# Blank rows written in long runs per partition, and a unit's rows loaded four to a partition

## The edit

The filling of `sent_rows` takes its zeros from `q1`, which is zeroed in the setup, as 13,312 B per partition, so that a partition writes one unbroken run of 26 rows (`(p a)` in place of `(a p)`). The filling of `sent_to` becomes one transfer, 1,040 B per partition. The first writing of `q1` (`diag1` of entry 0) waits for the filling; the first `shift1` no longer does. In `experts`, row 4p+q of a unit goes to partition p in place of row 128q+p, and the load of its numbers counts on a semaphore of its own, for which the scatter alone waits.

```diff
-BLANKS, BLANK_ROWS = 10, ROWS_ALL // 1280
+BLANKS, BLANK_W = 10, ROWS_ALL // 1280 * D
...
-            step(e.iota(no_row.bitcast(I32), [[128, ROWS_ALL // 128]], base=2 * B * T, channel_multiplier=1))
+            step(e.iota(no_row.bitcast(I32), [[1, ROWS_ALL // 128]], base=2 * B * T, channel_multiplier=ROWS_ALL // 128))
...
                 elif kind in ("diag1", "diag3"):          # GpSimd, and the same on ScalarE
                     e.wait_ge(slots_ready, DIAG_AT[u])
+                    if kind == "diag1" and m == 0:
+                        e.wait_ge(blanked, 16 * (BLANKS + 1))
...
                 if step_at == BLANK_STEP:                  # ScalarE
                     e.wait_ge(setup_pool, NPOOL)
-                    rows_by, to_by = (v.rearrange("(a p) d -> p a d", p=128) for v in (sent_rows, sent_to))
+                    zeros = q1[:, :, :, :].rearrange("p g h t -> p (g h t)").bitcast(F32)
+                    by = sent_rows.rearrange("(p a) d -> p (a d)", p=128)
                     for i in range(BLANKS):
-                        some = slice(i * BLANK_ROWS, (i + 1) * BLANK_ROWS)
-                        e.dma_start(rows_by[:, some, :], mx1[:, 0, :].unsqueeze(1).broadcast_to([128, BLANK_ROWS, D])).then_inc(blanked, 16)
-                        e.dma_start(to_by[:, some, :], no_row[:, some].unsqueeze(2).bitcast(U32),
-                                    allow_slow_non_contiguous=True).then_inc(blanked, 16)
+                        e.dma_start(by[:, i * BLANK_W:(i + 1) * BLANK_W], zeros[:, 0:BLANK_W]).then_inc(blanked, 16)
+                    e.dma_start(sent_to.rearrange("(p a) o -> p (a o)", p=128), no_row.bitcast(U32)).then_inc(blanked, 16)
...
                     if i > 0:                              # VectorE, negmax
                         e.wait_ge(ring_ready, AT[SHIFT13[i - 1]] + 1)
-                    if i == 0:
-                        e.wait_ge(blanked, 16 * 2 * BLANKS)
...
+        to_loaded = [sem(f"to_loaded{s}") for s in range(NB)]
...
                 def load_h(u):                             # SyncE, experts
                     row = e.value_load(units[0:1, 0, u:u + 1], min_val=0, max_val=E * B * T)
-                    e.dma_start(h_in[:, u % NB, :, :], sent_rows[bass.ds(row, TT), :].rearrange("(q p) d -> p q d", p=128)).then_inc(h_loaded[u % NB], 16)
-                    e.dma_start(to_in[:, u % NB, :].unsqueeze(2), sent_to[bass.ds(row, TT), :].rearrange("(q p) d -> p q d", p=128),
-                                allow_slow_non_contiguous=True).then_inc(h_loaded[u % NB], 16)
+                    e.dma_start(h_in[:, u % NB, :, :], sent_rows[bass.ds(row, TT), :].rearrange("(p q) d -> p q d", p=128)).then_inc(h_loaded[u % NB], 16)
+                    e.dma_start(to_in[:, u % NB, :], sent_to[bass.ds(row, TT), :].rearrange("(p q) o -> p (q o)", p=128)).then_inc(to_loaded[u % NB], 16)
...
-                    e.wait_ge(h_loaded[u % NB], 32 * (u // NB + 1))     # GpSimd, the scatter
+                    e.wait_ge(to_loaded[u % NB], 16 * (u // NB + 1))
...
-                    e.wait_ge(h_loaded[u % NB], 32 * (u // NB + 1))     # TensorE, turn_h
+                    e.wait_ge(h_loaded[u % NB], 16 * (u // NB + 1))
```

More of the change, by code:

```diff
@@ L263 @@
 ROWS_ALL = E * B * T + TT
-BLANKS, BLANK_ROWS = 10, ROWS_ALL // 1280
+BLANKS, BLANK_W = 10, ROWS_ALL // 1280 * D
 BLANK_STEP = next(i for i, s in enumerate(STEPS) if s[0]) + 2
-assert BLANKS * BLANK_ROWS * 128 == ROWS_ALL
+assert BLANKS * BLANK_W * 128 == ROWS_ALL * D and BLANK_W <= G1 * 4 * T
 def build(nc, a, out):
```

## The computation

```python
def reference(x, ctx_1024, _lenS2, ...):
    x = x + _L0_xattn_ref(_layernorm(x, axis=-1), ctx_1024, ...)      # 8 heads of 64
    x = x + _L0_ffn_ref(_layernorm(x, axis=-1), ...)                  # ternary weights, relu squared
    x = x + _L1_xattn_ref(_layernorm(x, axis=-1), ctx_1024, ctx_1024, _lenS2, ...)   # 16 heads of 8
    x = x + _L1_ffn_ref(_layernorm(x, axis=-1), ...)                  # causal attention, then the experts:

def _token_moe(h, gate_W, gate_b, exp_W1, exp_b1, exp_W2, exp_b2):
    logits = flat @ gate_W + gate_b
    top_v, top_i = jax.lax.top_k(logits, TOP_K)          # 2 of 8 experts
    w = jax.nn.softmax(top_v, axis=-1)
    w_full = w_full.at[jnp.arange(N)[:, None], top_i].add(w)
    for e in range(NUM_EXPERTS):
        mid = jax.nn.gelu(flat @ exp_W1[e] + exp_b1[e], approximate=False)
        out = out + w_full[:, e:e + 1] * (mid @ exp_W2[e] + exp_b2[e])
    return out
```

## The kernel as it stood

| what | value |
|---|---|
| median of 3 runs | 4874.91 us (4874.06 to 4880.92) |
| the profiled execution's own time | 4865.17 us |
| its span | 4863.4 us |
| busy: TensorE, VectorE, ScalarE, GpSimd | 4311.5, 2802.9, 2467.2, 1437.5 us |
| DMA | 136,851 packets, 95.54 MB |
| mean granted clock of TensorE | 0.959 of full speed |

### Its profile

The page is one execution under the profiler, slowest core; times in us unless marked ns, Lnnn a source line. Parts: engine busy times, 40 slices in busy tenths (PEclk is TensorE's granted clock), DMA queues, the critical chain, the costliest instruction groups (busy, mean ns, idle before and its releaser), DMA issues. The chain is left out here.

```text
span 4863.4 us, 70438 instructions
## 1 busy us (share of the span) xinstructions
PE 4311.5 (89%) x26802; PEld 2725.0 (56%) x26802; DVE 2802.9 (58%) x5658; ACT 2467.2 (51%) x4857; POOL 1437.5 (30%) x1342
## 2 busy tenths in 40 slices
PE   4089999999999999999999999999999999989375
PEld 2056565656565565656565656656565656554264
DVE  4025647566665656575666657575747566546255
ACT  1033655555555646555555546464555555465264
POOL 1044041423223241414232232414142423310233
PEclk9599999999999999999999999999999999998687
DMA  2900000000000000000000000000000000000155
GB/s 70 116 1 9 1 4 6 5 8 5 8 5 8 5 8 4 9 2 4 8 5 8 5 8 5 8 5 8 2 4 8 5 8 4 1 4 2 53 181 175
DMA packets 136851, 95.54 MB, mean 20 GB/s; under 512 B 53666, under 2 KB 117826, under 8 KB 136514
## 3 DMA queue, kind: packets, MB, share of 16 engines
q1 hardware_dynamic: 56578, 57.29, 3.7%
q10 hardware_dynamic: 72320, 21.37, 3.5%
q0 software_dynamic: 7616, 12.37, 0.8%
HBM read 35.26 MB, written 31.62 MB: 14 GB/s over the span
## 5 line engine op out<-in xcount | busy, mean ns | idle before, releaser
L973 ACT ACTIVATE probs<-st 123x512 f32<-123x512 f32 (+2 forms) x2688 | 1505.0, 601 | 1237.7 <-PE st L712 662.9
L1238 DVE TENSOR_REDUCE mpart<-rg 128x1 f32<-128x400 f32 (+1 forms) x3072 | 1613.7, 568 | 534.6 <-PE rg L810 281.8
L563 POOL TENSOR_TENSOR prob_sum<-prob_sum,probs 123x1024 f32<-123x1024 f32 (+1 forms) x384 | 931.5, 2426 | 1191.9 <-ACT probs L973 1164.9
L812 PE MATMUL rg<-k,q 128*128 128x400 f32 (+1 forms) x2048 | 738.5, 406 | 101.2 <-POOL q L600 33.6
L812 PEld LDWEIGHTS rg<-k,q 128*128 128x128 f32 x2048 | 383.5, 191 | 377.5 <-DVE mpart L1238 123.6
L716 PE MATMUL st<-q,k 128*123 128x512 f32 (+1 forms) x1664 | 543.6, 407 | 1.4 <-ACT q L1051 1.1
L707 PE MATMUL st<-q_hi,ctx_hi 128*123 128x512 f32 (+1 forms) x832 | 397.6, 478 | 146.6 <-ACT probs L973 139.8
L753 PE MATMUL av<-probs,v 123*9 123x256 f32 (+1 forms) x6656 | 516.0, 381 | 0.0
L748 PE MATMUL av<-probs,v 123*64 123x256 f32 (+1 forms) x3328 | 451.5, 392 | 0.0
L585 POOL TENSOR_TENSOR veps<-mv,eps 128x2 f32<-128x2 f32 x96 | 18.7, 195 | 1329.2 <-DVE mv L1155 1327.7
L810 PE MATMUL rg<-ctx_hi,q_hi 128*128 128x400 f32 (+1 forms) x1024 | 395.6, 415 | 5.8 <-ACT v L1010 3.0
(11 more groups left out here) (277 smaller groups left out, 6229.7 us busy)
## 6 DMA issues: line engine op xcount, KB each, us to landing
w_now<-w SPq DMA_DIRECT2D x46, 512.0 KB, 3.8
sent_rows<-mx ACTq DMA_DIRECT2D x10, 1664.0 KB, 22.0
scratch<-in_ctx SPq DMA_DIRECT2D x16, 799.5 KB
h_in<-sent_rows SPq DMA_DIRECT2D x23, 256.0 KB, 2.8
w_raw<-y_rows SPq DMA_DIRECT2D x16, 256.0 KB, 5.6
x_in<-in_x SPq DMA_DIRECT2D x16, 128.0 KB, 4.8
x_keep<-xr SPq DMA_DIRECT2D x16, 128.0 KB, 1.7
w_raw<-in_w ACTq DMA_DIRECT2D x4, 512.0 KB, 7.3
```

The costliest lines, as they stand in the source:

```text
L563: e.tensor_tensor(prob_sum[0:n, g, :], prob_sum[0:n, g, :], probs[0:n, s % 2, :], ALU.add).then_inc(sum_done, 1)
L812: mm(o, q1[:, g, h, qs], k1[:, g, cols], start=True, stop=True).then_inc(ring_ready, 1)
L973: e.activation(probs[0:n, s % 2, half * 512:(half + 1) * 512], st[0:n, k % 3, :], ACT.Exp, scale=SCALE0 if layer == "s0" else SCALE1).then ...
L1238: e.tensor_reduce(held[:, hq, part:part + 1], bank[:, 0:MXW[part]], AX.X, ALU.max).then_inc(ring_dve, 1)
```

## Measured

Change in run time: -3.1%.

| | before | after |
|---|---|---|
| median | 4876.2 us (4874.06 to 4880.92, 4 runs) | 4722.58 us (4721.43 to 4726.22, 4 runs) |
| span of the profiled execution | 4863.4 us | 4719.7 us |
| DMA packets, bytes | 136,851, 95.54 MB | 53,891, 95.54 MB |

The ratio is 0.9685, with a 95% interval of 0.9668 to 0.9702: 153.6 us less by the medians, 143.7 us less between the two profiled executions. The profiled execution of before was itself some 10 us faster than the timed ones.

The account below looks back on a forecast made before the run. The prediction took ScalarE's stall in issuing the filling, with TensorE waiting for its exponentials, as bounding the start, and waits for loads in `experts`; 140 + 6 + 10 = 156 us less gave 4719 us, range 4695 to 4765.

Parts of the forecast that it names:

- the stand of 146 us: Near the start, ScalarE issuing the filling of both arrays goes 146.43 us without work, all on the path; some 140 us return.
- 11 issues take about 5 us: Filling after the change: 11 issues with 128 long runs each take about 5 us, and ScalarE goes on while data moves.
- the transfers' own length: Filling near the start: the stall is the time the transfers themselves take, 17.04 MB in about 147 us, some 116 GB/s.
- The rival with long runs cut into many pieces: Filling: the queue still fills and half the stall stays, kernel near 4790 us; no separate chance given.
- The new wait ahead of the first writing of `q1`: Comes near 315 us after the change; even at 116 GB/s the filling ends near 240 us, so it costs nothing.
- At the start of `experts` 6 us: The first load of numbers takes 15.07 us on the chain, weight conversion waiting behind it; 6 us of it come back.
- the landing of the weights as the floor: Start of `experts`: only 6 us of the 15.07 us are taken back, since the weights have to land too.
- In the loop 10 us: Later in `experts`, TensorE waits 28.6 us in 12 times for the numbers; about 10 us less after the change.
- two reasons given: `experts` loop, for about 10 us less: TensorE needs the rows alone, issued before the numbers, and in a quarter of the pieces.
- A quarter of the pieces: `experts` loop: the rows TensorE needs come in a quarter of the pieces, one reason for the about 10 us less.

## Review

### Why the prediction was right

**The main cause.** The time fell because ScalarE no longer stands for 146.43 us in the issue of the filling, with TensorE waiting 139.8 us for its next exponential; it stands 18.29 us, and TensorE waits 11.7. The larger part of that stand was the 33,280 single words of 4 B, 0.13 MB, and not the 17 MB of zeros. With only the words put back the stand is 135.11 us and the kernel takes 0.9963 of the time of before, that is, nearly the whole gain is gone; with only the 512 B rows put back it is 65.45 us, and the kernel takes 0.9828. Words moved by themselves take about 110 us. Rows of 512 B by themselves end 69 us after the first issue, runs of 13 KB for the most part after 43 us. In the kernel before, words and rows lay in one queue and took about 155 us together (90 to 245 us), less than 110 + 69, so by these durations some 24 us of the two ran beside each other. The two parts put back one by one add 164 us to the stand, and both together 128; such an overlap would work that way, but how much of these 36 us it makes isn't shown.

**Point by point.**

- The prediction put the stand of 146 us wholly on the path, and gave 140 us back. The mechanism was right, the size a little high: 128.0 us. The term that failed is "11 issues take about 5 us". It was taken from the first issue of before, 0.43 us into an empty queue, and they took 18.29 us. (That first issue was also misread as 1,664 rows in 13 blocks: a transfer is 1,664 KB, which is 3,328 rows in 26 blocks of 128. The 5 us don't change by it.) With 20 transfers of half the length the same bytes took 34.28 us to issue while moving as fast, so the stand hangs on the number of transfers or runs, not on the bytes alone. On average an issue took 1.63 to 1.66 us, but single ones took 0.40 to 5.43 us, so that it is no fixed price; a queue with limited room is not excluded. The sum should have had a higher price for an issue behind others.
- It explained the stand by the transfers' own length, 17.04 MB at 116 GB/s. The length was right, but the rate was no rate of the bytes: with the words gone the same bytes move at 288 GB/s as 512 B rows and at 423 GB/s as long runs. The rival with long runs cut into many pieces (4790 us) did not come: the filling's 66,560 runs became 1,408, and the queue's packets fell from 72,320 to 7,024.
- The new wait ahead of the first writing of `q1` was said to cost nothing. It costs nothing: the last transfer of the filling lands near 143 us, the writing starts at 325.25 us.
- At the start of `experts` 6 us were forecast, and 2.7 us came (44.7 to 42.0 us from the first load to the first scatter). TensorE began to turn the first rows at 4474.81 us, but ScalarE took the result only 7.8 us later, since it was reading 23 unit numbers into registers until 4482.60 us. The forecast had named the landing of the weights as the floor, and missed this one. The 2.7 us need the longer runs: with the old layout and the new semaphore the stretch took 44.6 us, the first rows landed 12.34 us after their issue, and an issue of single words behind them stood for 7.36 us on SyncE. Whether the rows' or the words' layout does it isn't shown.
- In the loop 10 us were forecast and 9.9 us came (188.8 to 178.9 us from first to last scatter), but of the two reasons given only one bears: the transposes wait for the rows, which are issued 0.57 us ahead of the numbers and land without them. With that semaphore and the old layout the loop took 181.4 us, and with semaphore and new layout 181.4 to 182.4 us in three runs of the same chip job. So about 7.4 us can be put down to the semaphore, and the other 2.5 us of the 9.9 lie within what runs with equal loads differ by (178.9 to 182.4 us); that the sum came out so near to 10 is in part luck. "A quarter of the pieces" gave nothing: the rows land a median of 3.1 us after their issue, before 2.8.
- The sum of the trace is 143.7 us against 156 forecast. The medians differ by 153.6 us, closer to the forecast, because the timed runs of before are about 10 us longer than its profiled one. That closeness is not the forecast's merit.

The Trainium skill's page "DMA: Bandwidth & Descriptors", section Rules for kernel authors, states that a non-contiguous last dimension lowers to one descriptor per element and should be made contiguous. The traces agree, as far as packets show it: from 85 to 260 us ScalarE's queue had 66,880 packets before, about half of them under 512 B, and 1,584 after. The same page of the Trainium skill, section Specifications, gives 512 B as the least size for line rate. Here the measurement differs and decides: 512 B rows moved at 288 GB/s, 13 KB runs at 423 GB/s.

### What to carry to other kernels

A small array can be the dearest transfer: count the separate runs, not the bytes, and lay out both sides so that a partition writes one run. When an engine that computes also issues DMAs, look for its issues in the timeline, since they aren't counted as busy; and an issue that takes long may be standing behind the transfer ahead of it, as with the words put back, where issues of rows stood for 14 us and those of words for 0.46. Two loads that different engines need should count on two semaphores, the one needed first issued first.

### What was not expected of the hardware

- A single 4 B word costs more of the queue than a 512 B row: 3.3 ns (11.0 us / 3,328) against 1.8 ns (512 B at 288 GB/s), both with all DMA engines together. A run of 13,312 B takes about 31 ns at 423 GB/s, the time of some ten words.
- The DMA share reads 1.1 to 1.3 while 1 GB/s moves: a high share says that the engines are occupied, not that they carry data.
- ScalarE's reading of 23 numbers into registers takes from 4470.11 to 4482.60 us, 12.5 us in all, and became what the start of `experts` waits for.
